# Attention stage rebuilt on 32-row float32r tiles, with three ways to apply the causal mask

**Profile.** How to read it: one execution, slowest core, us unless ns; L and a number is a source line. 1 busy time by engine, 2 the same in 40 slices (tenths; PEclk the granted TensorE clock), 3 DMA queues, 4 the chain that set the end, 5 groups by cost and what they waited for, 6 DMA issues and landing times. The chain is left out here.

```text
span 1077.7 us, 18448 instructions
## 1 busy us (share of the span) xinstructions
PE 942.1 (87%) x6627; PEld 679.6 (63%) x6627; DVE 714.8 (66%) x1423; ACT 580.9 (54%) x959; POOL 383.7 (36%) x366
## 2 busy tenths in 40 slices
PE   3999898799953769999989999999699989959998
PEld 2667688699732445555555555554366668959985
DVE  5437686488496887787777887682243685738856
ACT  3444256477313447867666767747344433637742
POOL 2200377677312106161515341000130007767760
PEclk9999999799985789999999999999889989979999
DMA  7150222231320000000000000000113223222118
GB/s 208 40 176 5 87 75 55 68 100 39 109 72 1 1 1 1 2 1 2 3 3 2 2 2 2 2 2 2 50 40 114 71 42 99 55 61 87 59 40 237
DMA packets 79756, 54.40 MB, mean 50 GB/s; under 512 B 13360, under 2 KB 72368, under 8 KB 79408
## 3 DMA queue, kind: packets, MB, share of 16 engines
q1 hardware_dynamic: 73072, 41.25, 13.0%
q0 software_dynamic: 5120, 10.82, 3.4%
q10 hardware_dynamic: 1472, 1.12, 0.4%
HBM read 32.85 MB, written 20.19 MB: 49 GB/s over the span
## 5 line engine op out<-in xcount | busy, mean ns | idle before, releaser
L756 DVE TENSOR_TENSOR h<-ps,silu 128x512 f32<-128x512 f32 (+1 forms) x256 | 150.7, 589 | 202.5 <-ACT silu L486 199.3
L486 ACT ACTIVATE silu<-ps 128x512 f32<-128x512 f32 (+1 forms) x256 | 132.7, 518 | 279.7 <-PE ps L913 279.3
L1371 DVE TENSOR_REDUCE a_negm<-ps 128x1 bf16<-128x384 f32 (+3 forms) x352 | 217.8, 641 | 67.8 <-PE ps L1465 65.1
L1276 ACT ACTIVATE a_pm<-ps 128x1024 f32<-128x1024 f32 x160 | 164.1, 1028 | 78.1 <-PE ps L1486 76.4
L1463 PE MATMUL ps<-a_kt,a_qt 128*128 128x384 bf16 (+3 forms) x512 | 138.1, 312 | 18.0 <-DVE a_negm L1371 16.1
L1484 PE MATMUL ps<-a_qt,a_kt 128*128 128x384 bf16 (+3 forms) x512 | 116.7, 302 | 8.6 <-DMA a_qt<-a_nmt 4.7
L763 DVE TENSOR_TENSOR h_lo<-h,h_hi 128x320 fp32r<-128x320 f32 (+1 forms) x176 | 114.6, 651 | 0.0
L1463 PEld LDWEIGHTS ps<-a_kt,a_qt 128*128 128x128 bf16 x512 | 51.3, 101 | 95.3 <-DVE a_negm L1371 64.8
L913 PE MATMUL ps<-xgthi,whi 128*128 128x320 f32 x256 | 82.0, 320 | 23.9 <-POOL wlo L409 23.9
L1465 PE MATMUL ps<-mask_qk,ident_b 128*128 128x128 bf16 x512 | 100.6, 226 | 0.0
L1500 PE MATMUL ps<-a_pm,a_v 128*32 128x512 f32 (+3 forms) x1024 | 95.5, 444 | 1.1 <-ACT a_yt L1264 1.1
(11 more groups left out here) (236 smaller groups left out, 1949.2 us busy)
## 6 DMA issues: line engine op xcount, KB each, us to landing
routed_rows<-zero SPq DMA_DIRECT2D x16, 512.0 KB, 5.9
first<-routed_rows SPq DMA_DIRECT2D x20, 256.0 KB, 4.9
xn_rows<-xn SPq DMA_DIRECT2D x16, 256.0 KB, 2.4
wraw<-rg SPq DMA_DIRECT2D x16, 256.0 KB, 2.6
wraw<-ru SPq DMA_DIRECT2D x16, 256.0 KB, 3.0
wraw<-rd SPq DMA_DIRECT2D x16, 256.0 KB, 3.7
wraw<-routed_rows SPq DMA_DIRECT2D x12, 256.0 KB, 4.6
x<-x_in SPq DMA_DIRECT2D x4, 512.0 KB, 9.7
```

The costliest lines, as they stand in the source:

```text
L486: act.activation(s_[:, n % 2, 0:width(n)], ps[:, 2 * (n % 2), 0:width(n)], ACT.Silu).then_inc(S["silu_made"], 1)
L756: dve.tensor_tensor(h_[:, n % SPLITS, 0:w], ps[:, 2 * (n % 2) + 1, 0:w], s_[:, n % 2, 0:w], ALU.mult)\
L1276: act.activation(pm[j % 2][:, c, :], ps[:, bank:bank + 2, :].rearrange("p b c -> p (b c)"), ACT.Exp, scale=SC).then_inc(A["exp_made"], 1)
L1371: dve.tensor_reduce(negm[:, t, h:h + w], src, AX, ALU.max, negate=True).then_inc(A["m_reduced"], 1)
```

**Starting point.**

| what | value |
|---|---|
| time, median of 3 runs | 1077.91 us (1077.47 to 1078.0) |
| the profiled execution's own time | 1079.55 us |
| its span in the profile | 1077.7 us |
| TensorE busy | 942.1 us (87%) |
| VectorE busy | 714.8 us (66%) |
| ScalarE busy | 580.9 us (54%) |
| GpSimd busy | 383.7 us (36%) |
| first to last exponential of attention, start to start | 396.3 to 762.9 us |

**Reference program.**

```python
qkv = ternary_linear(layernorm(x), w_qkv)        # 16 query heads, 4 key heads, head size 8
q, k = rms_norm(q), rms_norm(k)                  # over the 8 elements of a head
q, k = rotary(q), rotary(k);  q = q * q_gain
scores = einsum("bqhd,bkhd->bhqk", q, repeat(k, 4)) / sqrt(8)
probs  = softmax(where(causal, scores, -inf))
y      = einsum("bhqk,bkhd->bqhd", probs, repeat(v, 4))
x      = x + ternary_linear(rms_norm(y), w_proj)
```

**Modification.**

- The parts of a head are now two float32r parts (a rounded value and its remainder) in 32 rows of a group: four key heads fill 128 partitions, and a scores matmul contracts 32 rows. Transposes of queries and keys become fp32; there are fewer of them.
- Scores for the exponential get no mask matmul. GpSimd sets the diagonal blocks of the exponentials to zero (`affine_select`, five per set of four heads), and the values wait for that.
- Scores for the maximum: the two long query tiles (512 and 384 keys) get their mask on VectorE, by an addition fused with the reduction, one head at a time; the two short ones keep a mask matmul, one for two heads.
- Work moves between engines: rotation and layer normalisation go from VectorE to GpSimd (but for the first sequence); the copies that stack bf16 parts go away; the power on GpSimd that gave the inverse root becomes logarithm and exponential on ScalarE with a refinement on GpSimd.
- The loop over sequences is unrolled, and the order of the jobs is new: per sequence 24 slots, with two maxima and one scores job in each, maxima 14 slots ahead. Row maxima go back in two halves per sequence by four DMAs each. Query, key and value tiles are three deep instead of two.

```diff
-                MAX = [(t, h, n, P * (t + 1)) for g in range(GROUPS) for t, n in enumerate((4, 2, 1, 1))
-                       for h in range(REP * g, REP * (g + 1), n)]
+                MAX = [(3, g, i, 1) for i in range(2) for g in range(NKV)] + [(2, g, i, 1) for i in range(2) for g in range(NKV)] +\
+                      [(1, g, 0, 2) for g in range(NKV)] + [(0, g, 0, 2) for g in range(NKV)]
...
                     @block.gpsimd
+                        def rotate_(b, n):
+                            if b > 0:
+                                rotate(pool, mine, b, n)
...
+                        def scores(q, c):
+
+                            if c == NS - 2:
+                                return
+                            pool.wait_ge(A["exp_made"], NS * q + c + 1)
+                            at = pm[q % 2][:, min(c, NS - 2), :]
+                            if c < 2:
+                                diag, pattern = at.rearrange("p (r q) -> p r q", r=2)[:, :, 0:P], [[0, 2], [1, P]]
+                            elif c == NS - 1:
+                                diag, pattern = at.rearrange("p (r q) -> p r q", r=NKV)[:, :, 0:P], [[0, NKV], [1, P]]
+                            else:
+                                diag, pattern = at.rearrange("p (r k q) -> p r k q", r=2, q=P)[:, :, 0:2, :], [[0, 2], [0, 2], [1, P]]
+                            pool.affine_select(out=diag, in_=diag, pattern=pattern, base=0, channel_multiplier=-1,
+                                               compare_op=ALU.is_ge, fill=0.0).then_inc(A["masked"], 1)
...
                     @block.scalar
+                        def high_q(b, n):
...
+                            act.copy(qn[:, :, :, n * HD:(n + 1) * HD], rot[:, :, 0:NH, :]).then_inc(A["q_high"], 1)
...
                     @block.vector
+                        def low_q(b):
...
+                            dve.tensor_tensor(qn[:, :, :, 2 * HD:3 * HD], rot[:, :, 0:NH, :], qn[:, :, :, 0:HD], ALU.subtract)\
+                               .then_inc(A["q_low"], 1)
...
+                        def maximum(m):
...
+                            if w > 1:
+                                last = dve.tensor_reduce(negm[:, half, t, 2 * g + i:2 * g + i + w],
+                                                     ps[:, BX + m % 2, 0:w * keys].rearrange("p (h k) -> p h k", k=keys), AX, ALU.max, negate=True)
                             else:
+                                last = dve.tensor_tensor_reduce(
+                                    out=unread[:, m % 2, 0:keys], in0=ps[:, BX + m % 2, 0:keys], in1=causal[:, SEQ - keys:SEQ],
+                                    scale=-1.0, scalar=-MASKED, op0=ALU.add, op1=ALU.min, accum_out=negm[:, half, t, 2 * g + i:2 * g + i + 1])
+                            last.then_inc(A["m_reduced"], 1)
...
                     @block.tensor
+                        def maximum(m):
...
+                            for n in range(w):
+                                mm = pe.matmul(ps[:, BX + m % 2, n * keys:(n + 1) * keys],
+                                               qt[b % 3][grp(g), 2 * half + i + n, t * P:(t + 1) * P], kt[b % 3][grp(g), 0:keys],
+                                               start=n == 0, stop=w == 1)
+                            if w > 1:
+                                ends = ps[:, BX + m % 2, 0:w * keys].rearrange("p (h k) -> p h k", k=keys)[:, :, keys - P:keys]
+                                mm = pe.matmul(ends, ident_b[:], bcast_at(mask_qk[:], 1, w), start=False, stop=True)
...
+                        def scores(q, c):
...
                             for r, k, o in SCORES[c]:
-                                out_ = ps[:, bank + o // 512, o % 512:o % 512 + SEQ - k * P]
-                                pe.matmul(out_, kt[p][:, 2 * j + r % 2, k * P:(k + 1) * P], qt[p][:, 2 * j + r // 2, k * P:SEQ],
-                                          start=True, stop=False)
-                                mm = pe.matmul(out_[:, 0:P], ident_b[:], mask_kq[:], start=False, stop=True)
+                                assert o // 512 == r % 2
+                                mm = pe.matmul(ps[:, bank + r % 2, o % 512:o % 512 + SEQ - k * P], kt[b % 3][grp(r), k * P:(k + 1) * P],
+                                               qt[b % 3][grp(r), i, k * P:SEQ], start=True, stop=True)
                             mm.then_inc(A["s_made"], 1)
```

More of the change, by code:

```diff
@@ L43 @@
 MASKED = -1e30
-HS = 64
-NEG_ROW = 32
+RG = 32
+NEG_ROW = 24
 SEG = SHT
@@ L1025, in attention @@
                 xat = t_("xat", [P, SEQ])
-                qkv = [t_(f"qkv{i}", [P, TPB, QKV]) for i in range(2)]
+                qkv = t_("qkv", [P, TPB, QKV])
                 sq = t_("sq", [P, TPB * HK, HD])
@@ L1033, in attention @@
                 rot = t_("rot", [P, TPB, HK, HD])
[L1034 to L1042, removed]
+                qn = t_("qn", [P, TPB, NH, RG], F32R)
+                kn = t_("kn", [P, TPB, NKV, RG], F32R)
+                qt = [t_(f"qt{i}", [P, REP, SEQ], F32R) for i in range(3)]
+                kt = [t_(f"kt{i}", [P, SEQ], F32R) for i in range(3)]
+                v1 = [t_(f"v1{i}", [P, TPB, NKV, 32]) for i in range(3)]
+                negm = t_("negm", [P, 2, TPB, 2 * NKV], BF16)
+                nmt = t_("nmt", [2 * NKV, SEQ], F32R)
+                causal = t_("causal", [P, SEQ])
+                unread = t_("unread", [P, 2, SEQ], BF16)
                 pm = [t_(f"pm{i}", [P, 5, 1024]) for i in range(2)]
                 yt = [t_(f"yt{i}", [P, SEQ]) for i in range(2)]
-                rden = t_("rden", [P, TPB, REP])
-                yn = t_("yn", [P, TPB, NH, HD])
+                rden = t_("rden", [P, TPB, NKV])
+                yn = t_("yn", [P, TPB, NKV, REP, HD])
                 ysq = t_("ysq", [P, TPB, DIM])
@@ L1061, in attention @@
                 NM = len(MAX)
+                NALL = HALVES * BATCH * NM
                 SCORES = [
                     [(0, 0, 0), (1, 0, 512)], [(2, 0, 0), (3, 0, 512)],
[2 rows of a table removed]
[2 rows of a table added]
                 ]
                 NS = len(SCORES)
-                WHERE = {(r, k): (c, o) for c, lot in enumerate(SCORES) for r, k, o in lot}
-                KEY_ORDER = (0, 1, 3, 2)
-                def order():
[L1077 to L1111, removed]
-                    return jobs
@@ L1114, in attention @@
[L1114 to L1135, removed]
@@ L1136, in attention @@
-                ORDER = order()
[L1138 to L1151, removed]
-                            mine.leave((BATCH - 4) // 2)
-                    for i in range(BATCH - 3, BATCH + 1):
-                        turn(i, i % 2)
+                NSEL = 5
@@ new lines, in attention @@
+                KEPT = {(r, k): (c, o) for c, lot in enumerate(SCORES[:4]) for r, k, o in lot}
+                KEPT.update({(r, 2): (4, 256 * r) for r in range(NKV)})
+                KEY_ORDER, KEY_MASKS = (0, 1, 3, 2), (2, 4, 4, 5)
+                LEAD = 14
+                SLOTS = 2 * SETS * BATCH * NS // 2
+                PERIOD = SETS * NS
+                PREPARE = {
+                    0: [("norm_x",)], 2: [("turn_x",)], 3: [("project", 0)], 4: [("project", 1)], 5: [("keep_v",), ("square",)],
+                    6: [("mean_square",)], 7: [("norm",)], 8: [("rotate", 0)], 9: [("rotate", 1)], 10: [("rotate", 2), ("rotate", 3)],
+                    11: [("rotate", 4)], 12: [("high_q", 0), ("high_q", 1), ("stack_k",)], 13: [("low_q",)], 15: [("turn_k",)],
+                    16: [("turn_q", 0)], 17: [("turn_q", 1)], 18: [("turn_q", 2)], 20: [("turn_q", 3)],
+                }
@@ new lines, in order @@
+                def order():
+                    jobs = [(job[0], 0, *job[1:]) for u in sorted(PREPARE) for job in PREPARE[u] if job not in (("keep_v",), ("turn_q", 2), ("turn_q", 3))]
+                    for at in range(-LEAD, SLOTS + PERIOD):
+                        q, c = divmod(at, NS)
+                        if at == -LEAD + 1:
+                            jobs += [("keep_v", 0), ("turn_q", 0, 2), ("turn_q", 0, 3)]
+                        if (at + 2) % (2 * NS) == 0 and 0 <= (at + 2) // (2 * NS) < HALVES * BATCH:
+                            jobs.append(("place", (at + 2) // (2 * NS)))
+                        if 0 <= at < SLOTS:
+                            jobs.append(("scores", q, c))
+                        for m in (2 * (at + LEAD), 2 * (at + LEAD) + 1):
+                            if m < NALL:
+                                jobs.append(("maximum", m))
+                        if 1 <= q <= SETS * BATCH and c < TPB:
+                            jobs.append(("values", q - 1, c))
+                            if c == TPB - 1:
+                                jobs.append(("keep_o", q - 1))
+                        if 1 <= q <= SETS * BATCH and c == NS - 1:
+                            jobs.append(("turn_y", q - 1))
+                        for name, slot in (("turn_out", PERIOD + 7), ("add_out", PERIOD + 9)):
```

(191 more changed lines are left out.)

297 lines of the change are left out of this document (125 added, 172 removed), and 4 rows, old and new, of the table SCORES.

**Forecast.** TensorE was taken to bound attention; at 40 to 42 us a sequence, first to last exponential takes about 325 us instead of 367, and the stage's start gives 6 more: 1078 less 48 is 1030 us, range 1000 to 1066.

**Effect.** Slower: a run takes 16.7% more time than it did.

The kernel after took 1256.92 us, the median of 4 runs (1248.96 to 1265.36), against 1077.69 us before (1077.19 to 1078.0): a ratio of 1.1665, 95% interval 1.1569 to 1.1761. It is slower by 179 us, where 48 us less was forecast.

What follows compares the result with a forecast made beforehand.

Steps and rivals of the forecast that it cites:

- So TensorE needs about 40 us: In attention, TensorE's work per sequence falls from about 46 us: masks take off 7.7, put back 1.7, fp32 transposes add 0.5.
- The masks: On TensorE in attention, 64 masks per sequence go and 16 double-width ones stay, at an estimated 0.06 us each.
- Short float32r matmuls: On TensorE in attention, their weight loads might hold them up and raise the 40 us; no size given.
- the allowance for waits: Waits between engines, which share two maximum banks, raise attention from TensorE's 40 us to 40 to 42 us a sequence.
- VectorE, put at 34 to 36 us a sequence: In attention, VectorE falls from 39 us, losing about 6 us of rotation, splitting and normalisation and gaining masked reductions.
- The masked maximum over 512 keys: On VectorE, the masked reduction was to cost what the 0.69 us plain reduction costs, and a tenth more.
- GpSimd's zeroing: In attention, 20 zeroings of exponentials a sequence, at 1.04 us for 512 elements, take an estimated 17 us.
- the strongest way to slower: GpSimd's zeroing costs three times the elementwise rate, 50 us a sequence; period 63 us, total near 1190 us; slower overall 0.15.
- The start of the stage: The start of attention, freed of slow powers and zero fills, gives perhaps 6 us more.

**Why the prediction was wrong.**

**The main cause.** The change makes TensorE's scores matmuls, those for the maximum and those for the exponential, contract 32 rows instead of 128 (the value matmuls keep their 128). With that the chip grants TensorE 1.2 GHz in most of attention instead of 2.4, though it is just as busy by the profile (46 to 49 us of 50 in the stretches from 400 to 850 us, 45 to 48 from 400 to 750 us before). With all 128 rows filled and no other change in instructions, types and waits, the clock went from 0.50 to 0.68 up to 0.97 to 1.00, and the time from 1256.92 to 1088.6 us: 168 us, nearly the whole of the 179 us lost. Two runs confirm it from other sides. Extra full-height matmuls put in front of the scores, worth an estimated 82 us of work at 2.4 GHz, made the kernel faster, 1163.44 us. The kernel before, stripped of its masks, went from 1042.95 to 1232.0 us when its own bf16 scores matmuls were cut to 32 rows. Why fewer rows bring a lower clock no run shows.

**The step that failed** is "So TensorE needs about 40 us" a sequence. It took the 46 us that TensorE worked before, with the granted clock at 1.00, took off the masks, added a little for transposes, and asked of 32 rows only whether they let matmuls run side by side. They do: at the clock of 0.50 two matmuls of 512 columns in different row groups held TensorE for 0.59 us, two in one row group for 0.85 us. But the 46 us held only at the clock of the matmuls that were being replaced. Counted from the first to the last exponential, TensorE worked 43 us a sequence before the change, 67 after it, and 46 with 128 rows filled. The forecast held the clock fixed while changing what TensorE did.

The Trainium skill, page "TensorE: Matmul & The Clock Gate", section "What's actually happening", puts the clock down to how busy TensorE has been recently. Read as busy time, this case does not fit it: 47 us of 50 at 1.00 before, 46.4 us of 50 at 0.50 after; the runs show that the rows a matmul fills count as well. Its section "Part 3: Packing small matmuls — row/col tiling" gives a speedup of 3.07 for four matmuls of 32 rows and says nothing of the clock; no job here packs four.

**The masks.** They were put at 0.06 us each on TensorE, and that time was taken off the kernel whole. Taking all 1024 out of the kernel before shortened TensorE's busy time by 50.2 us, 0.049 us each, but the kernel by 33.8 us, 0.033 each; VectorE is then busy 43 of 50 us, so part of the freed time may have gone into waiting for it. So the price on TensorE was near, and what failed is that all of it comes off the time.

**Short float32r matmuls.** The prediction named their weight loads as a risk and gave it no price. With 128 rows filled, going from float32r to bf16 operands took 25.7 us off, from 1088.6 to 1062.92: a load took 192 ns in float32r and 98 in bf16. The Trainium skill's page "TensorE: Matmul & The Clock Gate", section "Weight-path perf modes — Fast Weight Load (FWL) and DoubleRow", says that the fast load is for types other than FP32 and does not name float32r; here a float32r load took as long as one of plain FP32 weights in the same run, 192 against 189 ns. So even at the full clock the change would have won nothing in this form: 1088.6 us is above the 1077 of before. That run gives up the matmuls side by side in the scores, and no run has them at the full clock without added work; the run with added work, less its estimated 82 us, would come to about 1081 us, still no gain.

**What is still open.** The forecast of 1030 us lies 33 us below even the kernel with 128 rows and bf16 operands. There a sequence takes 47.8 us between the first and the last exponential, where 40 to 42 were forecast and 45.8 were measured before; the gain of 14 us comes from the stage's start, 28.5 us earlier. TensorE is busy 43 of 50 us there, and from 450 to 700 us it stood still for 13 us until row maxima had come back by DMA (1 us before the change), for 11 us until VectorE had freed a maximum bank, and for 6 us until VectorE had added to `x`. So the allowance for waits, 2 us a sequence at most, was too small; which part of the new order makes them, no run tested.

**The rest of the sum** was near. VectorE, put at 34 to 36 us a sequence, was busy 31 of 50 us with 128 rows filled, at 50.8 us a sequence: about 31. The masked maximum over 512 keys was put at 0.76 us and takes 0.77: 689 ns and 85 ns to read out its result. GpSimd's zeroing was put at 17 us a sequence and takes 10.9 (12 of 638 ns and 8 of 406). So the strongest way to slower that was named, a slow GpSimd, did not happen; the slower time came by a way that was not on the list. (The 1190 us given for it were counted from 49 us a sequence, the pace of mid-attention; from the 367 us between first and last exponential, as in the forecast itself, 63 us a sequence make about 1215.) The start of the stage, put at 6 us, gave 23.5.

**What to carry to other kernels.**

Cutting a matmul's contraction to a quarter of the rows can cost more than the columns it saves, since it can cost half the clock: after such a change read the granted clock of the stage before anything else, and carry a rate over from an old profile only with the condition under which it was measured. A cheap test is to let the operands take all 128 rows (here with the data of other heads; zeros were not tried), or to add full-height matmuls to a bank that is overwritten next; if added work makes the kernel faster and the granted clock of the stage rises, the clock was the cause. Small float32r matmuls are to be priced with their weight loads: here their records were 71 to 79 ns longer than in bf16, at 512 columns as at 128. And time taken off the busiest engine comes off the kernel only as far as the next wait allows: 50 us of masks on TensorE were 34 us of the kernel.

**What the runs showed of the hardware.**

- A TensorE that is busy 46 to 49 us of every 50 can stay at 1.2 GHz for hundreds of microseconds when its scores matmuls fill 32 rows: in the kernel after, of the nine stretches of 50 us from 400 to 850 us six stood at 0.50 and three at 0.59 to 0.68.
- In the kernel after the clock rose by itself a few times, as from about 745 to 770 us, after matmuls of full height (values and transposes) that came close together; from 592 to 600 us the same sequence of jobs ran and the clock stayed at 0.50, and why is open.
- With bf16 matmuls of 32 rows the clock wandered between 0.50 and 0.75 by stretches of 50 us; with full-height filler beside float32r ones of 32 rows it was 0.93 to 1.00 (400 to 800 us in both).
- Time spread grows with it: the four runs of the kernel after, at mean clocks of 0.735 to 0.750, lie 16 us apart, those of before within 1 us.
